# First rows gathered beside the set-up of the tables, and a share of the late attention iterations moved from ScalarE to VectorE

### Which function is being tuned?

```python
def layer0(x):                                   # neighbour sum, "resnorm"
    neighbor = segment_sum(edge_weight[:, None] * x[src], dst)
    out = x @ W1.T + b1 + (neighbor + neighbor * x) @ W2.T + b2
    out = where(out >= 0, out, 0.2 * out)
    return out / max(norm(out), 1e-12)

def attention(x):                                # used twice, with a relu between
    q, k, v = x @ Wq + bq, x @ Wk + bk, x @ Wv + bv      # 4 heads of 64
    e = edge_attr @ We
    kj, vj = k[src] + e, v[src] + e
    logits = sum(q[dst] * kj) / 8                # one per edge and head
    ex = exp(logits - segment_max(logits, dst)[dst])
    agg = segment_sum(vj * ex / (segment_sum(ex, dst)[dst] + 1e-16), dst)
    return agg + x @ Ws + bs

x = layernorm(x + layer0(x))
x = layernorm(x + attention2(relu(attention1(x))))
```

### Which lines change?

Part one, set-up and first pass: the two stages now share a `RowRing` made before the set-up, with the ring of x rows, the source indices, and the weights (which leave `q`, so that the set-up can put its temporary tiles there). `EARLY = 0, 7, 33`: GpSimd gathers x rows of tiles 0 to 6 after its first gather, of tiles 7 to 32 after the table gathers, and the rest (from tile `begun` = 33) in the pass. The source indices are loaded by SyncE right after its first load. GpSimd's memset of `acc` is gone; ScalarE writes the zeros instead (a copy scaled by 0 over 12740 columns) at the start of the set-up.

Part two, attention passes: for steps n >= LATE = T - LAG = 790, which are those of iterations 832 and later, VectorE makes the mask (one comparison) and multiplies head 3, in a new `late_part` between logits and adds; ScalarE keeps heads 0 to 2. TensorE waits for `late_masked` and `late_weighed` in these steps, beside `weighed`.

```diff
+class RowRing:
+    RING, GANG = 64, 4
...
+    def load_sources(self, e):
+        e.dma_start(self.src[:], self.t["src_cols"]).then_inc(self.src_got, 16)
+
+    def gather(self, e, i):
+        at = i % self.RING * D
+        if i == 0:
+            e.wait_ge(self.src_got, 16)
+        if i >= self.RING:
+            e.wait_ge(self.summed, i - self.RING + self.late)
+        e.indirect_dma_start(out=self.x[:, at:at + D], out_offset=None,
+                             **rows_of(self.t["x_rows"], self.src[:, i:i + 1])).then_inc(self.got[i // self.GANG % self.gangs], 16)
...
+    EARLY = 0, 7, 33
...
                 e.dma_start(firsts_i[:], t["dst_first"].to_broadcast([B1, s.tiles])).then_inc(firsts_got, 16)
+                ring.load_sources(e)
...
                 e.indirect_dma_start(out=cut_i[:], out_offset=None,
                                      **rows_of(t["dst_tiles"], tile_i[:, 0:1])).then_inc(cut_got, 16)
+                for i in range(EARLY[0], EARLY[1]):
+                    ring.gather(e, i)
                 e.wait_ge(reckoned, 20)
...
-                e.memset(acc[:], 0.0).then_inc(acc_clear, 1)
-                e.wait_ge(acc_clear, 1)
+                for i in range(EARLY[1], EARLY[2]):
+                    ring.gather(e, i)
...
             @block.scalar
             def _(e):
+                e.wait_ge(counted_off, 5)
+                e.activation(acc[:], one[:, 0:1].to_broadcast([P, B * VALS]), ACT.Copy, scale=0.0).then_inc(acc_clear, 1)
                 for g in range(G):
...
+        @block.gpsimd
+        def _(e):
+            for i in range(begun, s.tiles):
+                ring.gather(e, i)
...
+    LATE = T - LAG
...
+                def late_part(n):
+                    b, r, h = n // BATCH, n % BATCH + 1, H - 1
+                    e.wait_ge(summed, n - R + 1)
+                    e.tensor_scalar(mask[:, n % R, :], k["iota"][:], k["local"][:, n:n + 1], None, ALU.is_equal).then_inc(late_masked, 1)
+                    e.wait_ge(ex_done, b + 1)
+                    e.tensor_scalar(vals[:, n % R, h * HV:(h + 1) * HV], kvj[:, 2 + n % NV, h, :], ex[:, b % 2, h, r:r + 1], None,
+                                    ALU.mult).then_inc(late_weighed, 1)
...
+                    if LATE <= i - LAG < T:
+                        late_part(i - LAG)
                     if 0 <= i - LAG - 2 < T:
                         add_sums(i - LAG - 2)
...
-                        for h in range(H):
+                        for h in range(H if n < LATE else H - 1):
```

More of the change, by code:

```diff
@@ L218, in _ @@
                                 pattern=[[-1, P]], channel_multiplier=1).then_inc(ident_made, 1)
+                for i in range(EARLY[0]):
+                    ring.gather(e, i)
                 e.wait_ge(tiles_found, 5)
@@ new lines, in edge_pass_weighted, with _ @@
+def edge_pass_weighted(nc, ph, k, t, s, ring, begun, own_table):
+    T, R, SUMS = s.steps, 6, 4
+    slot = ph.sb("slot", [1, s.table], I32)
+    mask = ph.sb("mask", [P, R, P])
+    own = BlockProduct(ph, s, t["x_cols"], t["w1"], [t["b1"], t["b2"]], own_table, ph.psum("own")[:, 0:D])
+    sums = [ph.psum(f"sum{u}") for u in range(SUMS)]
+    slotted, masked, added = ph.sem("slotted"), ph.sem("masked"), ph.sem("added")
+    acc, summed = k["acc"], ring.summed
+    with nc.Block() as block:
+        @block.sync
+        def _(e):
+            own.load_weights(e)
+            for i in range(T):
+                if i in own.due:
+                    own.load(e, own.due[i] + 1)
+                    own.store(e, own.due[i])
+            own.all_stored(e)
+        @block.gpsimd
+        def _(e):
+            for i in range(begun, s.tiles):
+                ring.gather(e, i)
+        @block.tensor
+        def _(e):
+            e.wait_ge(slotted, 3)
+            rows_at = Numbers(e, "e0_rows", slot[:], (ring.RING - 1) * D)
+            for i in range(T):
+                if i in own.due:
+                    own.multiply(e, own.due[i])
+                if i < s.tiles:
+                    ring.gathered(e, i)
+                rows = ring.x[:, bass.ds(rows_at.at(i), D)]
+                e.wait_ge(masked, i + 1)
+                if i >= SUMS:
+                    e.wait_ge(added, i - SUMS + 1)
+                e.matmul(sums[i % SUMS][:, 0:D], mask[:, i % R, :], rows, start=True, stop=True).then_inc(summed, 1)
+        @block.vector
+        def _(e):
+            where = Numbers(e, "e0_where", k["acc_row"], (s.blocks - 1) * VALS)
+            e.tensor_copy(slot[:], k["tile_row"]).then_inc(slotted, 1)
+            e.wait_ge(slotted, 1)
+            e.tensor_scalar(slot[:], slot[:], ring.RING - 1, None, ALU.bitwise_and).then_inc(slotted, 1)
+            e.wait_ge(slotted, 2)
+            e.tensor_scalar(slot[:], slot[:], float(D), None, ALU.mult).then_inc(slotted, 1)
+            own.make_bias(e)
+            for i in range(T + 3):
+                if i < T:
+                    if i >= R:
+                        e.wait_ge(summed, i - R + 1)
+                    e.tensor_scalar(mask[:, i % R, :], k["iota"][:], k["local"][:, i:i + 1], ring.weight[:, i:i + 1],
+                                    ALU.is_equal, ALU.mult).then_inc(masked, 1)
+                n = i - 3
+                if n >= 0:
+                    rows = acc[:, bass.ds(where.at(n), D)]
+                    e.wait_ge(summed, n + 1)
+                    if n:
+                        e.wait_ge(added, n)
+                    e.tensor_tensor(rows, rows, sums[n % SUMS][:, 0:D], ALU.add).then_inc(added, 1)
+                if i in own.due:
+                    own.add(e, own.due[i])
```

178 lines of the change are left out of this document (66 added, 112 removed).

### What does the profiler show before the change?

The page is one execution under the profiler, slowest core; times in us unless marked ns, Lnnn a source line. Parts: engine busy times, 40 slices in busy tenths (PEclk is TensorE's granted clock), DMA queues, the critical chain, the costliest instruction groups (busy, mean ns, idle before and its releaser), DMA issues. The chain is left out here.

```text
span 5004.7 us, 107539 instructions
## 1 busy us (share of the span) xinstructions
PE 4281.4 (86%) x17694; PEld 3310.5 (66%) x17694; DVE 4008.2 (80%) x22604; ACT 2925.4 (58%) x10650; POOL 3098.4 (62%) x2997
## 2 busy tenths in 40 slices
PE   2665666669899999999999997899999999999979
PEld 1444444435478887878788774578888888888845
DVE  5555555568689999999999985789999999999946
ACT  0000000003248888888888884058888888888881
POOL 5777777730176776777667650377777777777710
PEclk9778777889999999999999997999999999999968
DMA  2444444425487777777777753587777777777724
GB/s 68 118 118 118 118 118 117 117 87 168 157 247 220 222 222 218 221 220 223 218 221 221 219 169 98 183 239 217 220 218 220 218 220 218 221 219 218 220 62 144
DMA packets 599574, 911.03 MB, mean 182 GB/s; under 512 B 92979, under 2 KB 453050, under 8 KB 598919
## 3 DMA queue, kind: packets, MB, share of 16 engines
q0 software_dynamic: 171408, 540.40, 37.3%
q1 hardware_dynamic: 427512, 363.76, 24.2%
HBM read 838.88 MB, written 64.92 MB: 181 GB/s over the span
## 5 line engine op out<-in xcount | busy, mean ns | idle before, releaser
L1161 POOL DMA_INDIRECT e_kv<-kv,src x1664 | 1613.6, 970 | 878.5 <-DVE e_kvj L1268 654.6
L1407 ACT ACTIVATE e_vals<-e_kvj,e_ex 128x65 f32<-128x65 f32 x6656 | 1750.2, 334 | 0.0
L1222 PE MATMUL e_sum<-e_vals,e_mask 128*128 128x260 f32 x3328 | 1075.5, 406 | 153.1 <-ACT e_vals L1407 152.5
L1276 DVE CUSTOM_DVE_ANT_0 e_kvj<-e_kvj,e_q 128x64 f32<-128x64 f32 x6656 | 1060.2, 213 | 3.1 <-PE e_q L1183 2.2
L1173 PE MATMUL e_e<-e_we,e_ea 112*128 112x256 f32 x3328 | 1000.3, 381 | 31.4 <-DMA e_ea<-attr_tiles 15.7
L1183 PE MATMUL e_q<-q,e_pick 128*128 x3328 | 996.8, 380 | 15.7 <-POOL e_pick L1152 15.6
L1174 PE MATMUL e_e<-e_we,e_ea 112*128 112x256 f32 x3328 | 989.7, 379 | 0.0
L488 PE MATMUL e_sum<-e_x,e_mask 128*128 x1664 | 588.3, 503 | 409.5 <-DMA e_x<-x_rows,e_src 278.9
L466 POOL DMA_INDIRECT e_x<-x_rows,e_src x783 | 741.8, 947 | 263.8 <-issue 179.1
L1358 DVE TENSOR_TENSOR acc<-acc,e_sum 128x260 f32 x1664 | 697.4, 419 | 161.3 <-PE e_sum L1222 100.8
L1222 PEld LDWEIGHTS e_sum<-e_vals,e_mask 128*128 128x128 f32 x3328 | 591.1, 194 | 347.4 <-issue 273.1
(11 more groups left out here) (214 smaller groups left out, 3323.3 us busy)
## 6 DMA issues: line engine op xcount, KB each, us to landing
e_ea<-attr_tiles SPq DMA_DIRECT2D x1664, 112.0 KB
e_spots<-locals SPq DMA_DIRECT2D x416, 128.0 KB
e_kv<-kv,src POOLq DMA_INDIRECT x1664
kv<-n_proj_rows SPq DMA_DIRECT2D x98, 256.0 KB
n_x<-x_rows SPq DMA_DIRECT2D x98, 128.0 KB
e_x<-x_rows,e_src POOLq DMA_INDIRECT x783
e_block_cols<-x_cols SPq DMA_DIRECT2D x49, 128.0 KB
own_rows<-e_block_rows SPq DMA_DIRECT2D x49, 128.0 KB
```

What stands on the lines that cost most here:

```text
L1161: e.indirect_dma_start(out=kv[:, u, :], out_offset=None, **rows_of(kv_rows, k["src"][:, i:i + 1])).then_inc(kv_got[u], 16)
L1222: e.matmul(sums[n % 2][:, 0:VALS], mask[:, n % R, :], vals[:, n % R, :], start=True, stop=True).then_inc(summed, 1)
L1276: dot = e.tensor_tensor_reduce(kvj[:, i % 2, h, 0:C], kvj[:, i % 2, h, 0:C], pe_q[i % 2][:, hs], 1.0, 0.0, ALU.mult, ALU.add, logit[:, j % ...
L1407: by_weight = e.activation(vals[:, n % R, h * HV:(h + 1) * HV], kvj[:, 2 + n % NV, h, :], ACT.Copy, scale=ex[:, b % 2, h, r:r + 1])
```

### What were the times without the change?

| | us |
|---|---|
| median of 3 runs | 5003.31 |
| lowest and highest | 4999.59 to 5007.39 |
| the profiled execution, its own time | 5006.51 |
| its span, first to last instruction | 5004.7 |
| set-up | 0 to 74.9 |
| first edge pass | 74.9 to 1103 |
| attention passes end (last add) | 3056.7 and 4866.9 |

### Faster or slower?

The edit saved 2.0% of the run time.

| us | before | after |
|---|---|---|
| median of 8 runs each | 5003.18 | 4905.21 |
| lowest and highest | 4998.50 to 5007.39 | 4895.98 to 4913.75 |
| ratio, 95% interval | | 0.980 (0.979 to 0.981) |
| profiled execution, own time | 5006.51 | 4902.47 |
| its span | 5004.7 | 4900.6 |

The change makes the kernel 2.0% faster. Of the 104.1 us between the two spans, 33.7 are there at the end of the first edge pass (1103.49 - 1069.75), 35.8 more at the end of the first attention pass, 32.2 at the end of the second, and 2.4 come in the last pass over the nodes.

What follows compares the result with a forecast made beforehand. GpSimd's gather queue was taken to bound the first edge pass and ScalarE the attention tails. Gains of 39 + 2 x 34 = 107 us off 5006.5 give 4899.5, or 4896 us on the median's scale, range 4885 to 4914.

Steps and rivals of the forecast that it cites:

- What bounds the kernel: GpSimd's queue of 783 gathers, 1.25 us each, bounds the first edge pass; ScalarE sets the tails' 1.68 us step.
- Parts 1 and 2: Set-up: seven early gathers cost 0.15 us; with the memset on ScalarE, VectorE's chain ends at 60.3 instead of 70.65.
- Part 3: Set-up: 26 gathers behind the table take 32.5 us; pass begins at 76.3 with the 34th gather, 43.5 us ahead.
- rival 2: Set-up: VectorE's chain holds the gathers beside it; GpSimd up to 16 us later, up to 11 lost, 4907; chance 0.1.
- Part 4: First edge pass: gather 64 waits 4.6 us (0 to 14) for 50 sums, leaving a gain of 39 us (29.5 to 43.5).
- Part 5: Attention tails: 0.75 us a step at full clock, about 5 us of softmax, tail 40.4 us, gain 34 us each.
- rival 1: Tails: TensorE stays at 1.2 GHz, gaining 29 us a pass instead of 34: 4906; chance 0.22.
- The rule weighed against part 3: Set-up: VectorE operations in two-port mode may lock out GpSimd's gathers; the pass's gathers were taken to speak against it for masks.
- Rivals 3 and 5: 3: head start buys nothing, 4935, chance 0.04. 5: tail steps run in series, 2.46 us each, 5030, chance 0.02.
- Rival 4: First pass and tails both at best: no wait at the ring, 0.70 us a step, 115.5 us gained, 4888; chance 0.1.

Runs made afterwards that it cites:

- The two halves alone: Kernel before with only the changed attention passes: 4929.58 us; kernel after with the attention passes as before: 4970.89 us.
- the mask-alone kernel: The kernel after, but VectorE makes only the late masks and ScalarE weighs all four heads again: 4917.50 us.
- the kernel with more operations: The kernel after with 15 more one-row VectorE operations behind its last set-up operation, each waiting for the one before: 4905.71 us, one run.

### Why was the prediction right, and where its steps were off?

Predicted 4896 us (4885 to 4914), measured 4905.21: in the range, 9 us over the forecast; on the scale of the profiled execution 4899.5 against 4902.47. The two gains are there, in the stretches named and with the engines named. That the sum comes so near is in part luck: several terms were off and cancel, as the points show. Point by point:

- **What bounds the kernel.** Right: the queue of GpSimd in the first edge pass (33.5 us earlier at its last gather for 34.6 at the 34th), ScalarE in the tails. The two halves alone, which add up, show that each gain comes from its own part of the change; that it is the queue, the kernel without early gathers shows (22.7 us later for 23.1 at its last gather); that it is ScalarE, the mask-alone kernel (a step of four products, 0.96 us).
- **Parts 1 and 2.** Right. 0.25 us for the seven gathers where 0.15 was said; ScalarE's clearing took 10.82 us and delayed nobody; VectorE's chain ended at 62.45 (60.3 predicted: the last cast came at 44.52, as said, and the rest took 1.6 us more). The memset put back on GpSimd costs its 10.7 us.
- **Part 3.** The step that failed. The 34th gather was to start at 76.3 and started at 85.31, a head start of 34.6 us and not 43.5. Two terms were mis-sized. "26 x 1.25 = 32.5 us" left out the four gathers held beside VectorE's chain, 3.9 us: rival 2 in part, at a quarter of the 16 us of its worst case. And "leaving a stage takes 1.34 us where nothing else is outstanding" was read at the end of an attention pass, where GpSimd had been idle for long; behind its own gathers it took 5.75, and 0.65 more to the first gather. These three, 3.9 + 4.4 + 0.65, are the 9.0 us.
- **Part 4.** "Gather 64 waits 4.6 us": it waited 1.3 beyond the usual gap. The slow start was shorter than the 10 us allowed for: the first four adds came 0.85 us apart (93.26 to 94.11 is the last such distance) and those behind them 0.62 to 0.70 (95.43 to 96.06), which makes some 0.9 us of the 2.3, an estimate. From the first matmul (90.20) to gather 64 it took 35.3 us, slow start and all, which is what 50 steps of 0.706 give without one. The prediction's 0.94 for a slow step was read too high as well: it is the busy time of four steps with the end of the last, and the adds there are 0.86 apart. That this is the pace of 1.2 GHz no row of that place shows, as the clock column has 1.00 there; steps of 0.86 at a granted clock of 0.50 are in the second tail, near 4748. The first masks came 5.0 us after the pass began, not 5.5, and the gathers 0.65. The range of the wait was 0 to 14. First pass together: 33.7 us instead of 39, inside the 29.5 to 43.5.
- **Part 5.** 68.0 us for both tails, as predicted (34.4 and 33.6 against 34 each), but two of its terms were off and cancel, which is luck. The steady step is 0.70 us, not 0.75 (2 us less over 42), and what is left for the last softmax is more than the 5 us put down for it: 41.0 - 42 x 0.70 - 3.9 = 7.7 in the second pass and 6.9 in the first. That rest holds the slow steps too, those of 0.86 us at 1.2 GHz, and isn't divided further. The clock is neither the forecast's nor rival 1's: full in the steady steps, and 0.70 to 0.84 in the windows with the softmax and just behind it. The mask-alone kernel shows the softmax's place: with a step of 0.96 from ScalarE, 42 x 0.96 + 3.9 = 44.2 leaves it nothing, and 44.3 and 44.8 were measured. My expectation of 47 to 51 for that kernel had added it once more on top.
- **The rest of the distance.** At the start of the last pass over the nodes the kernel is 101.7 us ahead, 5.3 less than the 107 of the sum, and that is the first pass. The medians are 98.0 apart, 3.7 less than that; the last pass varies by more than this, which is an explanation and not a proof, since the runs that were only timed have no trace.
- **The rule weighed against part 3.** The Trainium skill, page "SBUF — State Buffer", "Who interferes with whom", has tensor-scalar operations of VectorE in a two-port mode lock GpSimd out, and the engine that starts first goes ahead. The trace agrees for the gathers: the one at 59.56 beside L398 took 1.82 us, and the one at 67.84 of the kernel with more operations, 0.02 us ahead of a TENSOR_SCALAR, 0.95. By the same section an operation with two inputs in SBUF contends with what GpSimd reads there. A gather reads its indices from SBUF, and those at 62.75 and 65.73 beside TENSOR_TENSOR took 1.43 and 1.80 us: the trace agrees, but which access of the gather was held isn't shown. I had set the rule against the masks of the pass alone, took from the earlier trace rows that no gather was held there, and gave rival 2 a chance of 0.1. That reading was too quick. Of the 783 gathers before, 25 took 0.98 to 1.02 us, and 24 of these ended 0.82 us behind the end of a mask (in the kernel after 18 of 18 such gathers of the pass): masks hold gathers too, by less than 0.1 us. The operations that mattered were the long ones on one row.

Rivals 3 and 5 fell (33.7 us were gained in the first pass, and the steady late step is 0.70 us, not 2.46). Rival 4 had its step of 0.70 right and nothing else.

### What carries over to other kernels?

When work is moved forward on a queue, read three prices at the place where it lands and not elsewhere: what runs beside it there, what the barrier behind it costs with that engine as the last one, and how far ahead a ring lets it run. In a tail that loses one engine's work, split what is left until two engines meet (here at 0.70 us, where TensorE stands too), then look at the chain in it that depends less on the split (here the last softmax, half of the steps and most of the waits). And before a gain of a few microseconds is claimed, compare the starts of the stages; a stage that the edit doesn't touch moved the whole time by up to 16 us.

### What did the runs show of the hardware that was not expected?

- An indirect gather that starts while a VectorE operation on one row of 896 or more numbers is running is held to the end of it, by TENSOR_TENSOR as by TENSOR_SCALAR: 1.34 to 2.68 us instead of 0.95, ending 0.82 us behind the operation. In each of the kernels with this start it was the gathers beside the same four operations. Three gathers beside MEMSETs alone took 0.95 us. Beside the masks of the pass, some 0.34 us each, the longest gathers took 0.98 to 1.03 us and ended at the same 0.82 us behind a mask.
- GpSimd's drain at a barrier ended 4.5 us behind its last gather, and 4.6 us behind a memset that followed the gathers; behind gathers that had ended long before and a memset of 10.7 us it took 1.86. In two kernels with fewer early gathers it ended 5.8 and 3.2 us behind the last gather.
- The granted clock of one and the same pass over the nodes was 0.81 to 0.94 on average from kernel to kernel, and its length 141.6 to 125.6 us.
